# The store of the attention's result, moved from SyncE's queue to GpSimd's, in a transformer block with routed experts

## The diff under test

GpSimd begins the store of h2 itself, right behind the sum, after a wait for that sum's own semaphore. SyncE's step no longer has that store. Tiles, sizes, semaphores and their counts are the same.

```diff
-                def store_h2(n):
-                    need_alone(sp, passed["sp"], s["h2_ready"], n.before(1, 1))
-                    sp.dma_start(h2_out_rows[dyn(n)].rearrange("a p l d -> (a p) l d"), h2[n.par][:, :, :]).then_inc(h2_out[n.par], 16)
-
...
                     if has(i + -1, nb):
                         store_x2(i + -1)
-                    if has(i + -1, nb):
-                        store_h2(i + -1)
                     if has(i + 3, nb):
                         store_qk(i + 3)
...
                     if has(n + -2, nb):
                         need_alone(pool, passed["pool"], h2_out[n.par], (n + -2).landed())
                     sum_rows(n, h2[n.par], yw, hx[b], "h2_ready")
+                    need_alone(pool, passed["pool"], s["h2_ready"], n.before(1, 1))
+                    pool.dma_start(h2_out_rows[dyn(n)].rearrange("a p l d -> (a p) l d"), h2[n.par][:, :, :]).then_inc(h2_out[n.par], 16)
```

## The program it belongs to

```python
h = _L0_tok_ref(x, ...)                        # token mixer, with a layer norm
h = h + _L0_attn_ref(_layernorm(h), ...)       # attention; its sum is h2 in the kernel
h = h + _L0_ffn_ref(_layernorm(h), ...)        # routed experts

# at the end of the attention
f = 0.5 * tau + 0.5 * sigma
y = f @ Wo.T + bo
out = x + ln_w * (y - mu) * jax.lax.rsqrt(var + LN_EPS) + ln_b
```

## The kernel as it stood

| | |
|---|---|
| median of three runs | 4664.27 us (4656.8 to 4665.7) |
| profiled execution, its own time | 4653.29 us |
| span of the profile | 4651.5 us |
| busy: PE, DVE, ACT, POOL | 93%, 70%, 63%, 59% |
| granted TensorE clock, mean | 0.971 of full speed |

### One profiled run, no edit

The page is one execution under the profiler, slowest core; times in us unless marked ns, Lnnn a source line. Parts: engine busy times, 40 slices in busy tenths (PEclk is TensorE's granted clock), DMA queues, the critical chain, the costliest instruction groups (busy, mean ns, idle before and its releaser), DMA issues. The chain is left out here.

```text
span 4651.5 us, 100497 instructions
## 1 busy us (share of the span) xinstructions
PE 4331.4 (93%) x33344; PEld 3425.5 (74%) x33408; DVE 3245.5 (70%) x6444; ACT 2925.1 (63%) x4250; POOL 2756.0 (59%) x2504
## 2 busy tenths in 40 slices
PE   5999999999999999999999999739999999999998
PEld 3677776666766766676766767429999999999997
DVE  3788888878887887887887788635555555555554
ACT  1899898888888988988888889722222222222221
POOL 3565566666666666666666666644555555555553
PEclk9999999999999999999999999869999999999999
DMA  3333333323332423242423233222323323322222
GB/s 102 66 80 67 76 67 73 79 61 75 66 79 61 83 58 80 62 81 57 84 65 75 61 79 71 42 75 46 64 45 63 62 44 63 54 54 45 45 46 32
DMA packets 182832, 300.94 MB, mean 65 GB/s; under 512 B 35301, under 2 KB 155367, under 8 KB 169063
## 3 DMA queue, kind: packets, MB, share of 16 engines
q1 hardware_dynamic: 121622, 224.34, 22.3%
q0 software_dynamic: 57344, 67.41, 9.0%
q10 hardware_dynamic: 3408, 3.67, 0.4%
HBM read 170.80 MB, written 123.21 MB: 63 GB/s over the span
## 5 line engine op out<-in xcount | busy, mean ns | idle before, releaser
L1628 ACT ACTIVATE h_f<-h_ps 128x512 f32<-128x512 f32 x512 | 305.5, 599 | 997.7 <-PE h_ps L1596 979.7
L1015 DVE TENSOR_REDUCE rmax<-b_ps 128x2 f32<-128x512 f32 x1024 | 702.8, 686 | 222.0 <-PE b_ps L610 216.6
L1531 POOL DMA_INDIRECT out<-eo,out_id x256 | 429.9, 1679 | 513.3 <-DMA out<-eo,out_id 318.8
L1039 DVE TENSOR_SCALAR z_sb<-raw_ps 128x1024 int32<-128x1024 int32 x512 | 624.0, 1219 | 58.9 <-PE raw_ps L636 38.9
L878 ACT ACTIVATE u_sb<-u_sb,one 128x1024 f32<-128x1024 f32 x512 | 588.8, 1150 | 97.0 <-POOL u_sb L1297 81.9
L1297 POOL TENSOR_TENSOR u_sb<-zb 128x512 f32<-128x512 f32 x512 | 533.1, 1041 | 120.2 <-POOL zb L1293 97.3
L1608 PE MATMUL o_ps<-w_hi,ht_hi 128*128 128x256 f32 x2048 | 581.2, 284 | 0.0
L1608 PE MATMUL o_ps<-w_lo,ht_hi 128*128 128x256 f32 x2048 | 576.2, 281 | 0.0
L1608 PE MATMUL o_ps<-w_hi,ht_lo 128*128 128x256 f32 x2048 | 576.2, 281 | 0.0
L866 ACT ACTIVATE p_sb<-sh_ps 128x1024 f32<-128x1024 f32 x512 | 520.2, 1016 | 68.0 <-PE sh_ps L636 68.0
L884 ACT ACTIVATE g_sb<-u_sb 128x1024 f32<-128x1024 f32 x512 | 541.8, 1058 | 29.9 <-PE pv_ps L650 2.9
(11 more groups left out here) (172 smaller groups left out, 9667.8 us busy)
## 6 DMA issues: line engine op xcount, KB each, us to landing
qk_dram<-qkp SPq DMA_DIRECT2D x384, 128.0 KB
q_stack<-qk_dram SPq DMA_DIRECT2D x384, 128.0 KB
k_stack<-qk_dram SPq DMA_DIRECT2D x64, 384.0 KB
xb<-in_x SPq DMA_DIRECT2D x64, 256.0 KB, 4.0
k_stack<-qk_dram SPq DMA_DIRECT2D x64, 256.0 KB
x_dram<-x SPq DMA_DIRECT2D x64, 256.0 KB, 4.6
out<-h SPq DMA_DIRECT2D x64, 256.0 KB, 5.5
w_raw<-in_w_experts SPq DMA_DIRECT2D x7, 2048.0 KB, 8.0
```

Of the source, the lines that this page charges most:

```text
L1015: dve.tensor_reduce(rmax[:, slot(h), :], b_ps[:, :].rearrange("p (l m) -> p l m", l=2), AX, ALU.max)\
L1039: dve.tensor_scalar(z_sb[b][:, :, :].rearrange("p j n -> p (j n)").bitcast(I32), raw_ps[:, :, :, :].rearrange("p j m n -> p (j m n)").bitc ...
L1531: pool.indirect_dma_start(out=out, out_offset=bass.IndirectOffsetOnAxis(ap=out_id[q.b][:, j:j + 1], axis=0), in_=eo[q.b][:, j, :], in_offs ...
```

## On the chip

The kernel now needs 1.0% more time.

The kernel after takes 4714.26 us (median of 6 runs, 4704.51 to 4717.97), the kernel before 4664.97 us (6 runs, 4655.22 to 4668.41): 49 us more, a ratio of 1.0101 with a 95% interval from 1.0085 to 1.0118. The profiled execution has a span of 4715.0 us.

A forecast was written before the change was run, and what follows sets the result against it. It took TensorE, busy about 95% of the first stage's 64 turns, as the bound. Of ScalarE's 50 to 95 us slip a quarter, 20 us, was to reach TensorE: 4684 us, range 4636 to 4738.

The forecast's parts named there:

- the path by way of ScalarE: First stage: GpSimd's later polynomials make ScalarE slip, 50 to 95 us over 64 turns unabsorbed; 20 us reaches TensorE.
- What GpSimd pays: Behind the sum, before two polynomials: about 0.3 us to see the sum end, plus the store, 1.3 to 2.0 us a turn.
- What reaches ScalarE first: At the first polynomial behind the store: 0.53 us of slack, then ScalarE slips 0.8 to 1.5 us a turn.
- How much of it TensorE feels: ScalarE and VectorE waits of about 1 us each and GpSimd's 2.2 us idle absorb most; a quarter, 20 us, arrives.
- The transfer: Leaving SyncE's queue gains nothing; the store moves 8 us forward into the stack loads, and mrow's meeting them counts as nothing.
- The other side: At TensorE's mrow wait: half goes, 0.5 us a turn, GpSimd's delay is absorbed whole, 4632 us; chance of faster 0.28.

## Review

### Why the prediction was wrong

It forecast 20 us more; the change costs 49 us. The direction held, and so did the path by way of ScalarE; the part of the delay that waits would absorb was set too high.

- **What GpSimd pays.** The prediction gave the wait for the sum's end 0.3 us and the store 1.0 to 1.7 us, together 1.3 to 2.0 us of GpSimd's time a turn. Measured: a gap of 1.64 us, 0.76 until the store can begin and 0.82 for the store. The total is right, but by luck: the first part was put too low and the second too high.
- **What reaches ScalarE first.** It expected a slip of 0.8 to 1.5 us at the polynomial behind the store (0.53 us of slack). Measured: a wait of 1.26 us a turn at that polynomial, 81 us over 64 turns. Right.
- **How much of it TensorE feels: the step that failed.** It held that waits of about 1 us on ScalarE and VectorE, and GpSimd's 2.2 us of idle time behind the polynomials, would absorb three quarters, leaving 20 us; no row stood behind that share. Measured: 49 of these 81 us, about 60%, arrived.
  - ScalarE's wait did absorb. It is a wait for TensorE, just ahead of mrow (the row maxima, which TensorE needs back), and it fell from 40.9 to 3.5 us in 2100; mrow is made only 0.31 us later. VectorE's wait for TensorE (for v_sb) fell from 46.2 to 0.9 us.
  - But ahead of that wait ScalarE makes rs, a scale for the mixer's norm, and rs ends 1.20 us later (6.46 us after the attention's sum, 5.26 before; means). VectorE's hn needs rs and starts at 6.50 in place of 5.35; GpSimd's mixer norm needs hn and starts at 7.76 in place of 6.61. GpSimd's idle time in front of the norm was a wait for this hn. It moved along with the delay, and shrank only from 2.2 to 1.8 us a turn.
  - From the norm's start to the end of the next polynomial behind it (pair 3) GpSimd takes as long as before, 10.1 us (medians 10.06 and 10.11). So that polynomial is late too, and ScalarE waits for it 1.32 us a turn, against 0.26. This second wait was not in the prediction.
- **The transfer.** Taking the store out of SyncE's queue was to gain nothing, and its new time, among the stack loads, was counted as nothing. From 500 to 2600 us neither trace has a wait of TensorE for those loads. TensorE's wait for mrow fell, from 48.3 to 34.1 us in 2100 us, but this earned nothing that the time shows. With the store left to SyncE and GpSimd only delayed by 1.52 us a turn, the kernel was 0.94% slower (0.63 to 1.24), against 1.01% with the change. So GpSimd's time is enough for the loss, within these intervals.
- **The other side.** The way to 4632 us needed the delay to be absorbed whole; the wait for mrow did shrink, the delay was not absorbed.

**The main cause**, then, is the 1.64 us a turn that GpSimd spends on the store between the attention's sum and the polynomials behind it. The kernels that differ from the one before in this delay show it (GpSimd's delay as a median, the norm's start as a mean):

| kernel | GpSimd's delay a turn, us | mixer's norm starts after the sum's end, us | slower by (95% interval) |
|---|---|---|---|
| before | 0 | 6.61 | |
| store by GpSimd, one polynomial later | 0.60 | 7.04 | 0.43% (0.29 to 0.56) |
| store by SyncE, GpSimd delayed by a small fill | 0.91 | 7.27 | 0.68% (0.35 to 1.00) |
| store by SyncE, GpSimd delayed by a larger fill | 1.52 | 7.66 | 0.94% (0.63 to 1.24) |
| the change | 1.64 | 7.76 | 1.01% (0.85 to 1.18) |

The loss grows with the delay, and with the lateness of the norm, although neighbouring intervals overlap. With the store one polynomial later the kernel took 4681.87 us, and ScalarE's wait for the first polynomial was 0; but the delay was shorter there as well, since the sum had ended. So what the wait for the first polynomial costs, apart from the later ones, is not shown, nor that the late norm alone makes the loss.

**A tempting cause that was not it.** The delay also pushes the next polynomial onto two short VectorE operations on the way to mrow, which then take 487 and 783 ns in place of 241 and 304 (medians). They looked like 0.6 us a turn lost on TensorE's one steady wait for a transfer. With that polynomial held until they were done they were short again, and the kernel still was 1.03% slower (0.69 to 1.36). In the change they end 6.18 us after the sum, before rs (6.46), so the time that they lost is time in which hn would have waited for rs: with them short, hn started at 6.49 in place of 6.50 us. That they carry a small part is not excluded, since holding the polynomial made the norm 0.23 us later. Where ScalarE is not late, it is otherwise: with the store one polynomial later they end at 5.96 us and rs at 5.63, and hn is 0.44 us later than before. There the collision is the likely path of the 0.43%; no run took it away in that kernel.

**A place that looked free.** With the store behind both polynomials, in GpSimd's idle time, the norm started on time (6.57 us), so for GpSimd's own work that time was slack. The kernel was still 0.76% slower (0.51 to 1.01): TensorE waited longer for mrow (58.8 us in 2100), and its granted clock over the whole run was 0.961 to 0.964, against 0.965 to 0.972 before. What makes those waits longer was not tested.

What stays open: which of TensorE's waits carries the 0.77 us a turn (49 us in 64 turns) was not followed link by link. In 2100 us its direct waits for the row maxima grew by 18.5 us and for f_sb, an output of ScalarE, by 13.9 us, and that for mrow shrank by 14.2 us.

### To carry to other kernels

Before counting an engine's idle time as slack, ask what it waits for: if the thing waited for is made from the delayed work, by way of another engine, the idle time moves along with the delay. A wait absorbs a delay only for what comes behind it on its engine. Beginning a transfer costs the engine that begins it its own time (here 1.64 us on GpSimd, against 0.40 us of a queue on SyncE whose next entry had to wait anyway), so begin it where its data has long been ready and no other engine needs the next work soon, and look at which small, awaited transfer it will then meet. A stretched instruction on a path is a cause only if taking the stretch away gives the time back; where two inputs are late, the one that is less late costs nothing until the other is mended.

### What the hardware showed

- A short VectorE operation beside a GpSimd operation can last until about that one's end: mparts from 1032.19 took 0.78 us and ended at 1032.97, GpSimd's multiplication ran from 1031.77 to 1032.81; alone it takes 0.30 us. The Trainium skill's page "SBUF — State Buffer", section "Who interferes with whom", says that a VectorE instruction with two inputs in SBUF contends with a GpSimd instruction that reads SBUF, and that the order of issue decides who blocks. This case's trace agrees: this operation has two inputs in SBUF and started second (783 ns in the median with the change, 306 ns with the polynomial held back).
- With GpSimd's store begun 2.7 us before mrow's issue, TensorE's waits for mrow were longer (13 of 45 over 1.5 us) than with SyncE's store 2.3 us after it (6 of 42) or with GpSimd's store 6.4 us before it (2 of 40). But with SyncE's store 2.7 and 3.2 us after it and GpSimd delayed, 7 and 9 of 45 were over 1.5 us. After some of the long ones in the first of these kernels the granted clock fell from 1.00 to 0.50 (1.2 GHz), for about 6 us in the one looked at, seven times in 45 turns; the waits before these falls took 1.55 to 2.33 us. That the two transfers' meeting makes the wait was not tested by itself.
- GpSimd's direct store of 256 KB (128 partitions of 2 KB) held the engine 0.82 us, no longer than an indirect store of 128 short rows (about 1.0 us); 0.76 us passed between the sum's end and the store, against 0.37 us between two dependent operations.
